# Value products of eight heads in one visit instead of two of four

### What is the reference?

```
x_origin, x_emap, x_lbp = jnp.split(x, 3, axis=1)
h = cross_attn(x_origin, x_emap) + cross_attn(x_origin, x_lbp)
    # in each: xn = layernorm; q = x1 @ Wq.T + bq; k, v from x2
    # dots = q k^T * scale; attn = softmax(dots); out = attn v; out @ Wo.T + bo
h = h + attention(layernorm(h))
h = h + expert_ffn(layernorm(h))      # argmax of the router's logits, relu, relu
```

### What was edited?

Visits 0 and 1 of the value products stand together in slot 8, ahead of the shift rows of side 0 (before: slots 6 and 8). Visits 2 and 3 stand together in slot 0 of the next iteration, with the shift rows of side 1 behind them and the z products behind those (before: visit 2 in slot 12, visit 3 in slot 2 of the next iteration behind the shift rows). The product qk2 goes from slot 1 to slot 2. ScalarE's copies follow: the copy of the outputs and of the shift rows of side 1 come in slot 0, ahead of the copy of z.

```diff
@@ tensor: iteration
                             max_pair(slot, b, kb)
+                    if slot == 0 and on("D"):
+                        pv(2, d, kd)
+                        pv(3, d, kd)
+                    if slot == 0:
+                        if on("C"):
+                            wait(pe, sh_low[1], c + 1)
+                            wait(pe, shT_taken[0], c + 1)
+                            if on("A"):
+                                wait(pe, xT_kv_taken, a + 1)
+                            if on("E"):
+                                wait(pe, x2T_taken, e + 1)
+                            shift_turn(1)
                     if slot == 0 and on("A"):
...
-                    if slot == 1:
+                    if slot == 2:
                         if on("E"):
...
                             pe.matmul(m2[0:D + 1, 0:NT], a2_sb[:], x2T[:], start=True, stop=True).then_inc(qk2_ready, 1)
-                    if slot == 2:
-                        if on("C"):
...
-                            shift_turn(1)
-                    if slot == 2 and on("D"):
-                        pv(3, d, kd)
...
-                    if slot in (6, 8, 12) and on("C"):
-                        pv((6, 8, 12).index(slot), c, kc)
+                    if slot == 8 and on("C"):
+                        pv(0, c, kc)
+                        pv(1, c, kc)
@@ scalar: iteration
+                    if slot == 0 and on("D"):
+                        output_take(d)
+                    if slot == 0 and on("C"):
+                        shift_take(1, c)
                     if slot == 0 and on("A"):
...
-                    if slot == 1:
+                    if slot == 2:
                         if on("E"):
...
-                    if slot == 2 and on("C"):
-                        shift_take(1, c)
...
-                    if slot == 3 and on("D"):
-                        output_take(d)
```

### What does the profiler show before the change?

How to read it: one execution, slowest core, us unless ns; L and a number is a source line. 1 busy time by engine, 2 the same in 40 slices (tenths; PEclk the granted TensorE clock), 3 DMA queues, 4 the chain that set the end, 5 groups by cost and what they waited for, 6 DMA issues and landing times.

```text
span 1424.7 us, 42213 instructions
## 1 busy us (share of the span) xinstructions
PE 1369.3 (96%) x14349; PEld 954.5 (67%) x14349; DVE 1069.9 (75%) x2394; ACT 976.1 (69%) x1796; POOL 760.0 (53%) x1796
## 2 busy tenths in 40 slices
PE   4999999999999999999999999999999999999996
PEld 2457667677677766767767676776776776677664
DVE  3677877877777787887787787788778778778742
ACT  1467676777777777777777777777777777777662
POOL 2455555555555555555555555555555555555331
PEclk9899999999999999999999999999999999999996
DMA  2222222222212212222221221221222222122100
GB/s 64 63 63 64 47 57 64 52 48 64 60 43 61 64 45 57 64 49 51 64 58 43 63 63 46 57 64 46 54 64 55 46 63 63 44 60 58 33 7 6
DMA packets 108042, 76.07 MB, mean 53 GB/s; under 512 B 56389, under 2 KB 107846, under 8 KB 108010
## 3 DMA queue, kind: packets, MB, share of 16 engines
q1 hardware_dynamic: 108010, 75.65, 22.7%
HBM read 51.52 MB, written 24.06 MB: 53 GB/s over the span
## 4 chain that ended last, share of the span: by engine, by line
PE 91%; issue 3%; DMA 2%; SPq 1%; DVE 1%; ACT 1%; POOL 1%; POOLq 0%; DVEq 0%; ACTq 0%
PE o_bank L415 17%; PE exp_bank L399 12%; PE m L641 9%; PE max_bank L384 8%; PE m L454 5%; PE m L587 4%; PE m L519 4%; PE m L424 4%; PE m L566 4%; PE m L509 4%; PE m L426 3%; PE m L554 3%; PE m L464 2%; PE m L494 2%; PE m L634 2%
## 5 line engine op out<-in xcount | busy, mean ns | idle before, releaser
L819 DVE TENSOR_REDUCE neg_max<-max_bank 125x4 f32<-125x1000 f32 x512 | 612.0, 1195 | 53.9 <-PE max_bank L384 43.1
L666 ACT ACTIVATE probs<-exp_bank 125x1000 f32<-125x1000 f32 x512 | 513.0, 1002 | 143.0 <-PE exp_bank L399 142.7
L415 PE MATMUL o_bank<-probs,v_aug 125*32 125x250 f32 x4096 | 273.4, 380 | 0.0
L399 PE MATMUL exp_bank<-q_stack,k_stack 51*125 51x250 bf16 (+1 forms) x2048 | 219.4, 293 | 6.4 <-issue 4.1
L384 PE MATMUL max_bank<-k_stack,q_stack 48*125 48x250 bf16 x2048 | 198.3, 271 | 5.9 <-DMA k_stack<-k_parts 4.2
L1011 POOL TENSOR_TENSOR st<-st,minus_half 125x2 f32<-125x2 f32 (+1 forms) x192 | 175.6, 915 | 15.1
L399 PEld LDWEIGHTS exp_bank<-q_stack,k_stack 51*125 51x125 bf16 (+1 forms) x2048 | 97.6, 131 | 102.5 <-issue 78.5
L415 PEld LDWEIGHTS o_bank<-probs,v_aug 125*32 125x32 f32 x4096 | 118.8, 110 | 66.3 <-issue 32.5
L1043 POOL TENSOR_TENSOR z_parts<-z_rest,z_parts 128x500 bf16<-128x500 f32 x64 | 68.4, 1068 | 168.8 <-DVE z_parts L853 168.8
L1025 POOL TENSOR_TENSOR sh_parts<-neg_max,one 125x16 bf16<-125x16 f32 x128 | 27.6, 216 | 227.7 <-DVE neg_max L819 225.7
L641 PE MATMUL m<-x_rows,w_sb 128*128 128x250 f32 x512 | 145.7, 408 | 1.5 <-ACT x_rows L730 0.8
(11 more groups left out here) (113 smaller groups left out, 2455.1 us busy)
## 6 DMA issues: line engine op xcount, KB each, us to landing
x_in<-x SPq DMA_DIRECT2D x64, 187.5 KB
k_parts<-z_parts SPq DMA_DIRECT2D x128, 93.8 KB, 3.0
k_stack<-k_parts SPq DMA_DIRECT2D x128, 93.8 KB
k_stack<-k_parts SPq DMA_DIRECT2D x128, 62.5 KB
q_parts<-z_parts SPq DMA_DIRECT2D x64, 93.8 KB, 2.4
q_stack<-q_parts SPq DMA_DIRECT2D x128, 46.9 KB
q_stack<-shift_parts SPq DMA_DIRECT2D x256, 5.9 KB
q_stack<-q_parts SPq DMA_DIRECT2D x128, 31.2 KB
```

The lines of the kernel that those rows point to most:

```text
L399: last = pe.matmul(exp_bank[0:P, m, kt * NT:(kt + 1) * NT], k_stack[k][at:at + rows, side, pair, kt * P:(kt + 1) * P], q_stack[k][at:at + ...
L415: last = pe.matmul(o_bank[32 * j:32 * j + 32, side * NT:(side + 1) * NT], v_aug[k][:, side * R + kt, head, :], probs[:, head, kt, :], star ...
L666: act.activation(probs[:, head:head + 2].rearrange("p h k q -> p h (k q)"), exp_bank[0:P, :, 0:R * NT], ACT.Exp, scale=SCALE).then_inc(exp ...
L819: dve.tensor_reduce(neg_max[:, side].rearrange("p r (m g) -> p m r g", g=PAIRS)[:, :, :, pair], max_bank[0:P, :, 0:R * NT].rearrange("p m ...
```

### How fast was the old version?

| what | us |
|---|---|
| median of 3 runs (1428.75 to 1432.65) | 1428.93 |
| the profiled execution's own time | 1426.53 |
| its span | 1424.7 |
| TensorE busy, matmuls | 1369.3 |
| TensorE busy, weight loads | 954.5 |
| VectorE busy | 1069.9 |
| ScalarE busy | 976.1 |
| GpSimd busy | 760.0 |

### What was predicted before the run?

TensorE, busy 96% of the span at 20.89 us an iteration, sets the time; the 1.4 us stall less merging nets about 1.0 us, plus up to 0.6: 59 to 94 us over 59 iterations, so 1505 us (1462 to 1532).

### Did it help?

Run time went up by 20.2%.

The kernel got slower: 1718.89 us (median, 1711.21 to 1724.06) against 1429.37 us, ratio 1.2016 with the 95% interval 1.1962 to 1.2069. That is 289.5 us more, nearly four times the rise that was forecast (1505 us would have been 76 us more), and above the range.

What follows compares the result with a forecast made beforehand.

Steps and rivals of the forecast that it cites:

- the late z: Slot 0: z_rest about 1.7 us later, VectorE's work through slot 6 moves along, max scores of slot 8 start 1.4 us late.
- the rival by which VectorE absorbs the delay: VectorE absorbs late z in uncounted gaps; merging and filled wait (some 0.45 us) remain: 1402 us; chance of faster 0.12.
- The second wait: Slot 14's reduction frees slot 0's max scores with 0.41 us to spare; TensorE about 1 us early loses up to 0.6 us.
- the forecast's terms: From slot 8 on: one visit gained, one lost, merging saves 0.3 us; up to 0.6 us lost at slot 0.
- The merging: Four visits of value products (1.05 us each) merged into two save only seams between tile shapes: 0.3 us an iteration.

### Why was the prediction wrong?

The forecast was 1505 us (1462 to 1532), the measured time 1718.89 us. The direction held; the size did not.

**The main cause.** The 58 iterations with all seven stages take 25.61 us each instead of 20.98, which is 268 of the 289.5 us; the rest lies in the iterations at the start and the end. (The forecast multiplied by 59; one too many, worth under 2 us.) About 1.9 us of the 4.63 us is a longer path at full clock, most of it (1.4 us) because two visits of value products (passes of four heads) now stand in slot 0 ahead of what VectorE waits for. About 2.8 us, or 160 us of the run, is TensorE's clock, which falls from its upper level (2.4 GHz) to the lower one (1.2 GHz) in slots 4 to 8 of nearly every iteration. It falls there because slots 2 to 7 lost two visits of value products, and what stayed there is mostly small products (32 to 128 columns). The test: with exp scores (250 columns, like the value products) repeated in slots 2, 4 and 6, the clock came back from 0.860 to 0.979 and the time fell from 1718.89 to 1571.93 us, though TensorE had more to do, the visits were still merged and the z products still late.

**The step that failed.** The prediction counted the waits that the late z makes and priced everything at the clock of the kernel before. It had no term for the clock, and gave no reason for leaving it out; the runs show 2.8 us an iteration in its place. It took the visits in slots 2 and 6 for work that can stand anywhere; they were also the dense work of a stretch of small products.

**The late z (held, but not the whole of that path).** The prediction said that z_rest, VectorE's part of the z products, would come 1.7 us late, that all of VectorE's work up to slot 6 would move with it, and that the max scores of slot 8 would start 1.4 us late. Counted from the max scores of slot 0, z_rest came 1.8 us later and the max scores of slot 8 1.43 us later (11.45 us instead of 10.02, means at full clock). VectorE's stretch from z_rest to the end of the reduction of slot 6 took 7.29 us, as before (7.37), so the rival by which VectorE absorbs the delay fell. What the prediction didn't see is a second way to the same delay: the max scores of slot 2 stand behind the same two visits. With z put ahead of the value products again, and the visits still merged, they came 4.10 us behind those of slot 0 instead of 2.30, VectorE waited for them, and 0.93 of the 1.43 us stayed. That kernel took 1610.33 us, 108 us less, but most of this is the clock (0.920 instead of 0.860); the 0.50 us that the path got shorter are 29 us over the 58 iterations.

**The second wait (held, a little small).** The max scores of slot 0 were forecast to wait up to 0.6 us for VectorE's reduction of slot 14. In the kernel after they start, in one iteration, 0.70 us behind the exp scores of that slot, where it was 0.26 us before, and TensorE is idle for 0.28 us of it; the max scores of slot 14 come late too (0.49 instead of 0.26 us behind their exp scores). In the one iteration from 300 to 1300 us that kept its clock, the way from the max scores of slot 8 to those of the next slot 0 took 11.34 us instead of 10.96: 0.4 us more, where the forecast's terms gave between 0.3 less and 0.3 more.

**The merging (held).** 0.3 us an iteration was deducted for fewer seams, an estimate with no row behind it. A merged visit of slot 0 at full clock lasts 1.72 us from its start to that of the shift rows (887.01 to 888.73), against 0.98 us from the start of visit 0 to that of the product behind it and 0.87 us from visit 1 to its shift rows: 0.13 us a pair, 0.26 us for the two. So the iteration at full clock grew by 1.9 us, somewhat more than the 1.0 to 1.6 us forecast; over 58 iterations that alone would have given about 1538 us, just above the range. The clock makes the rest of the miss.

**What fell on the way.** The first theory after the result was that the waits let the clock fall. With work repeated in the waits (exp scores in slots 0 and 8, the product qk2), TensorE's wait for VectorE's maxima went from 27.8 to 2.6 us and that for z_rest in slot 2 from 26.3 us to nothing, but the clock stayed at 0.877 in an execution of 1712.86 us, and the median was 1739.89 us. The rival, that two merged visits lower the clock, fell by two runs: merged visits with dense work in slots 2, 4 and 6 kept the clock, and visits of side 0 moved to slots 8 and 10, not merged, still lost it in 8 of 44 iterations.

The Trainium skill, page "TensorE: Matmul & The Clock Gate", section "What's actually happening", says that the slow clock is the default and that recent activity of the array releases it. The traces agree with that: without the dense visits in slots 2 to 7 the clock was granted at 0.860 of full speed, with dense work in their place at 0.979. The same page of the Trainium skill, section "A second HAM failure mode: psum-queue depth-cycling", puts the swinging clock of another kernel down to frequent short idle times between groups of matmuls. In this kernel filling them did not stop the swing: 97% busy and a clock of 0.877. The measurement decides, and here the idle times alone are not the cause.

**What stays open.** Which property of the dense work counts (columns, rows, or both) was not taken apart, and neither was whether it is the place of the repeated work or its amount (24 matmuls an iteration in slots 2 to 6, against 16 in slots 0 and 8 and one more qk2, which did not help). Nor was why, in a loop whose iterations are alike, some stretches of iterations keep the clock and others lose it: with the waits filled, iterations of 22.8 us at full clock and of 27.3 us came in long rows of either kind. The repeats in slots 2 to 6 also filled part of the waits; filling waits alone did not help, but whether both together were needed was not tried. With the z products put ahead of the value products the clock no longer fell in slots 4 and 5, only in slot 8, though slot 2 lacked its visit there too; what took that fall away is not shown.

### What carries over to other kernels?

Before work is moved on a TensorE that is busy all the time, look at what is left behind in the stretch that it leaves: dense work among small products may be what holds the clock there, and the busy share did not tell here (97% at a clock of 0.877, 95% at 0.979). Read the granted clock of a changed kernel iteration by iteration; it separates a longer path from a slower clock at once. And where an engine off the path runs nearly without a gap between two hand-overs, as VectorE does from z_rest to slot 6, a delay of the first comes out nearly whole at the second (1.8 us late at z_rest, 1.43 us late at slot 8). Before such a delay is put down to one late input, look for the next input that the same move holds up: here the max scores of slot 2 stood behind the same two visits.

### What did the runs show of the hardware?

The granted clock fell to half in a TensorE that was nearly never idle: in the kernel after with work repeated in its waits, it was busy for 27.20 us of an iteration of 27.32 us by the records, at a mean clock of 0.81. The price is large: such an iteration of that kernel took 22.8 us at full clock, 4.5 us less. In the kernel after, a fall at the merged visit of slot 8 was short (an iteration of 24.68 us at 0.93); one that came earlier, among the small products of slots 4 and 5, held on to the end of slot 8 (26.34 us at 0.81).
